# Row maxima of an edge list laid out by destination on TensorE instead of VectorE

**Profiler page.** The page is one execution under the profiler, slowest core; times in us unless marked ns, Lnnn a source line. Parts: engine busy times, 40 slices in busy tenths (PEclk is TensorE's granted clock), DMA queues, the critical chain, the costliest instruction groups (busy, mean ns, idle before and its releaser), DMA issues.

```text
span 7755.1 us, 171446 instructions
## 1 busy us (share of the span) xinstructions
PE 4767.6 (61%) x54765; PEld 4234.3 (55%) x54844; DVE 4537.4 (59%) x12020; ACT 2578.4 (33%) x8926; POOL 3450.1 (44%) x3472
## 2 busy tenths in 40 slices
PE   4555554556577777776646665666566566656665
PEld 3444444455436666665536655566566556555665
DVE  4555554444424444444147775777577757776776
ACT  1111111244410000000005653556365536554564
POOL 4777776644327766661004332343233323333332
PEclk6555556677656667676877776777677667766776
DMA  5111111255422222222543323232332333233332
GB/s 195 24 23 23 24 23 21 43 120 115 109 103 82 66 78 69 73 69 71 179 125 83 84 77 52 76 83 69 59 83 75 61 68 84 80 47 79 81 84 37
DMA packets 524391, 581.03 MB, mean 75 GB/s; under 512 B 333405, under 2 KB 404754, under 8 KB 501810
## 3 DMA queue, kind: packets, MB, share of 16 engines
q1 hardware_dynamic: 416434, 483.69, 20.5%
q0 software_dynamic: 107776, 95.21, 8.9%
HBM read 427.12 MB, written 151.50 MB: 75 GB/s over the span
## 4 chain that ended last, share of the span: by engine, by line
PE 26%; DVE 24%; issue 12%; DVEq 11%; ACT 9%; POOL 9%; DMA 7%; SPq 2%; ACTq 0%; POOLq 0%
ACT room L1345 6%; PE bank L1060 6%; POOL cells L763 6%; PE bank L1041 4%; DVE room L2036 3%; DVE acc L2062 3%; PE bank L1142 3%; DVE room L2047 2%; DVEq L2063 2%; POOL rows L783 2%; DMA room<-dense 2%; ACT rel_more L1362 2%; DVEq L1774 2%; DMA rows<-table,at 2%; PE bank L1071 1%
## 5 line engine op out<-in xcount | busy, mean ns | idle before, releaser
L783 POOL DMA_INDIRECT rows<-table,at x1600 | 1558.7, 974 | 2942.9 <-ACT at L1319 1633.7
L1142 PE MATMUL bank<-zp,pick 128*128 128x66 bf16 x27375 | 1071.9, 206 | 236.5 <-ACT room L1333 122.7
L1142 PEld LDWEIGHTS bank<-zp,pick 128*128 128x128 fp8e4 x27375 | 1054.2, 106 | 289.5 <-issue 282.0
L1345 ACT ACTIVATE room<-room,exE 128x64 f32<-128x64 f32 x4625 | 1124.9, 392 | 16.5 <-DVEq L2063 16.5
L763 POOL DMA_INDIRECT cells<-chunkA,chunk_at x806 | 842.1, 1045 | 396.4 <-issue 293.0
L1164 PE MATMUL bank<-rel_more,hot 128*128 128x162 f32 x2600 | 654.6, 439 | 266.1 <-ACT rel_more L1362 266.1
L1164 PEld LDWEIGHTS bank<-rel_more,hot 128*128 128x128 f32 x2600 | 620.5, 301 | 273.5 <-issue 144.2
L1116 PE MATMUL bank<-newmax,edge_y 128*128 128x2 f32 x540 | 131.8, 349 | 670.5 <-DVEq L2130 670.5
L1116 PEld LDWEIGHTS bank<-newmax,edge_y 128*128 128x128 f32 x540 | 120.2, 310 | 704.2 <-DVEq L2130 704.2
L2036 DVE TENSOR_TENSOR room<-room 128x1458 f32<-128x1458 f32 x625 | 461.9, 739 | 39.4
L1333 ACT COPY room<-bank 128x462 f32<-128x462 f32 x750 | 332.5, 508 | 350.8 <-PE bank L1142 349.9
(11 more groups left out here) (378 smaller groups left out, 9572.1 us busy)
## 6 DMA issues: line engine op xcount, KB each, us to landing
pick<-picks SPq DMA_DIRECT2D x150, 1168.0 KB, 6.8
room<-dense SPq DMA_DIRECT2D x75, 800.0 KB, 4.3
attrE<-attrs SPq DMA_DIRECT2D x125, 314.5 KB, 2.8
picks<-pick SPq DMA_DIRECT2D x25, 1168.0 KB, 4.5
rows<-table,at POOLq DMA_INDIRECT x1600
est<-sortedA SPq DMA_DIRECT2D x165, 150.0 KB, 5.0
dense<-room SPq DMA_DIRECT2D x25, 832.0 KB, 3.6
dense<-room SPq DMA_DIRECT2D x25, 768.0 KB, 3.6
```

Of the source, the lines that this page charges most:

```text
L783: nc.gpsimd.indirect_dma_start(buffer[:, t, 0:width], None, table, bass.IndirectOffsetOnAxis(ap=index[:, t:t + 1], axis=0)).then_inc(lande ...
L1142: mm = nc.tensor.matmul(unit_at[p][u][:, k * GW:(k + 1) * GW], pick[p][:, n, :], zp[:, t // RANKS * GROUP + half, part * GW:(part + 1) * G ...
L1345: ins = nc.scalar.activation(inner[:, 0:FEAT, t], rowsE[p][:, t, 0:FEAT], ACT.Copy, scale=exE[p][:, t * HEADS + 1:t * HEADS + 2])
```

**Starting point.**

| what | value |
|---|---|
| time, median of 3 executions | 7778.17 us (7776.28 to 7780.58) |
| the profiled execution: time | 7756.81 us |
| the profiled execution: span | 7755.1 us |
| PE busy | 4767.6 us, 61% |
| VectorE (DVE) busy | 4537.4 us, 59% |
| ScalarE (ACT) busy | 2578.4 us, 33% |
| GpSimd (POOL) busy | 3450.1 us, 44% |
| granted TensorE clock, mean | 0.68 of full speed |

**Computes.**

```python
def _gat_layer(x, src_f, dst_f, edge_attr_full, W, b, eW, eb, att):
    N = x.shape[0]
    C = EMB                                   # 64, HEADS = 2
    edge_emb = (edge_attr_full @ eW.T + eb).reshape(-1, HEADS, C)
    xt = x @ W
    x_j = xt[src_f].reshape(-1, HEADS, C) + edge_emb
    x_i = xt[dst_f].reshape(-1, HEADS, C)
    alpha = (jnp.concatenate([x_i, x_j], axis=-1) * att[None]).sum(-1)
    alpha = jax.nn.leaky_relu(alpha, NEG_SLOPE)
    amax = jax.ops.segment_max(alpha, dst_f, num_segments=N)[dst_f]
    ex = jnp.exp(alpha - amax)
    denom = jax.ops.segment_sum(ex, dst_f, num_segments=N)[dst_f] + 1e-16
    a = ex / denom
    out = jax.ops.segment_sum(x_j * a[..., None], dst_f, num_segments=N)
    return out.mean(axis=1) + b
```

**Change tried.** The list's rows used to be laid out by VectorE: `far` holds -1e30 wherever a row's destination is not this column, and `scored` is the one-hot tile times the row's maximum plus `far`; TensorE transposes `scored`. Now ScalarE writes `hotm`, the one-hot tile minus 1, in bf16, just ahead of its copy of `hotT`; TensorE sums two products into the same PSUM bank: `hotm` times an identity scaled by 2^100 (for both heads at once, 256 columns), and the row maxima, broadcast as the stationary operand, times the f32 identity (128 columns, one for each head and row tile). VectorE's `foreign` and the four layout instructions of `score` are gone; one signal instead of two is given in each direction.

```diff
-        scored = edge_y[:, 0:HEADS * Q * P].rearrange("p (h q e) -> p h q e", h=HEADS, q=Q)
-        far = sb("far", [P, Q, P])
+        hotm = sb("hotm", [P, Q, P], BF16)
+        big = sb("big", [P, P], BF16)
...
             def across(number):
+                pe.wait_ge(g_scored, number + 1)
+                by_head = across_at.rearrange("p (h q e) -> p h q e", h=HEADS, q=Q)
+                for q in range(Q):
+                    nc.tensor.matmul(by_head[:, :, q, :], hotm[:, q, :], big[:].unsqueeze(1).broadcast_to([P, HEADS, P]),
+                                     start=(q == 0), stop=False, skip_group_check=True)
                 for hd in range(HEADS):
-                    pe.wait_ge(g_scored, number * HEADS + (hd + 1))
                     for q in range(Q):
-                        dst = across_at[:, (hd * Q + q) * P:(hd * Q + q + 1) * P]
-                        mm = nc.tensor.transpose(dst, scored[:, hd, q, :], ident[:])
-                    mm.then_inc(g_across, 1)
+                        mm = nc.tensor.matmul(by_head[:, hd, q, :], row_max[:, q * 2 + hd:q * 2 + hd + 1].broadcast_to([P, P]),
+                                              ident[:], start=False, stop=(hd == HEADS - 1 and q == Q - 1),
+                                              skip_group_check=True)
+                mm.then_inc(g_across, 1)
...
-            def transposed(number):
+            def transposed(number, p):
                 act.wait_ge(g_T, number + 1)
+                nc.scalar.activation(hotm[:], hot[p][:], ACT.Copy, bias=-1.0)
                 nc.scalar.copy(hotT, turned_at).then_inc(g_Tc, 1)
...
+            V.tensor_scalar(big[:], ident[:], BIG, None, ALU.mult)
...
-                def foreign(step):
-                    for q in range(Q):
-                        V.tensor_scalar(far[:, q, :], iota_row[:], row_loc[:, bass.ds(step * Q + q, 1)],
-                                        FAR, ALU.not_equal, ALU.mult)
...
                     dve.drain()
-                    for hd in range(HEADS):
-                        for q in range(Q):
-                            ins = V.scalar_tensor_tensor(scored[:, hd, q, :], hot[p][:, q, :],
-                                                         row_max[:, q * 2 + hd:q * 2 + hd + 1], far[:, q, :],
-                                                         ALU.mult, ALU.add)
-                        ins.then_inc(g_scored, 1)
+                    dve.sem_inc(g_scored, 1)
...
-                    dve.wait_ge(g_across, number * HEADS + HEADS)
+                    dve.wait_ge(g_across, number + 1)
...
                     weigh(p)
-                    foreign(n + 1)
```

More of the change, by code:

```diff
@@ L29 @@
 FAR = -1.0e30
+BIG = 2.0 ** 100
 GROUP = 2
@@ L1355, in step @@
                     exponentials(steps + i * 2 + p, p)
-                    transposed(steps + i * 2 + (p + 1))
+                    transposed(steps + i * 2 + (p + 1), 1 - p)
                     if cells_too:
@@ L1370, in _ @@
                 kept(0, 0)
-                transposed(steps)
+                transposed(steps, 0)
                 with act.Fori(0, NB // 2) as i:
@@ L2186, in _ @@
                 blk = targets(0, 0)
-                foreign(0)
                 score(first, 0, l * (pairsA + 1) + 1, l * (pairsA + 1) + 1)
```

**Outcome.** New time over old: 1.0038, so close to no change.

The changed kernel took 7806.73 us (median of 7, 7797.93 to 7820.72) beside 7776.83 us (median of 7, 7773.1 to 7780.58) for the kernel before: ratio 1.0038, 95% interval 1.0026 to 1.0049, about 30 us slower. The profiled execution of the changed kernel has a span of 7799.4 us.

What follows compares the result with a forecast made beforehand. VectorE and ScalarE were taken to arrive together at VectorE's reduction, ScalarE's chain growing 0.3 us: 120 x 0.3 = 36 us, less some 10 us slack, plus about 4 us without cells, +30 us, 7808 us; range 7778 to 7832 us.

Steps and rivals of the forecast that it cites:

- The meeting point: VectorE's reduction at L2062, in steps with cells: both engines arrive together, so VectorE's saved 1.6 us a step can't be cashed.
- Its size: ScalarE's copy into hotm, at the head of its chain, lengthens that chain by about 0.3 us a step.
- The sum: Whole kernel: 120 x 0.3 = 36 us, less some 10 us, plus about 4 us, giving +30 us.
- steps with cells: 24 or 25 of 26 loop steps in each of five layers, also handling dense cells; 120 x 0.3 us charged.
- slack: Up to 0.1 us at the reduction in steps with cells, taking some 10 us off the 36 us.
- the ten steps without cells: Loop steps without dense cells: PE's longer layout may show, up to 1 us each, about 4 us in all.
- TensorE's layout: PE's layout from 5616.60: even at three times 0.63 us it ends before the reduction does, so hidden in steps with cells.
- The other way: More PE work keeps its clock up, shortening ScalarE's 51 matmuls: chain 1 us shorter, 7658 us; faster by over 0.2%: 0.11.

**Why the prediction was right.**

It forecast 7808 us in a range of 7778 to 7832, slower with a chance of 0.69; 7806.73 us was measured.

**The meeting point.** The prediction held that VectorE's 1.6 us a step, saved ahead of the reduction of the cells' second head, couldn't be cashed, because ScalarE's 37 scalings end at the same moment. In the changed kernel the reduction waits for them in all 120 steps, for 257.4 us (211.0 us in 97 by the profile's own count, and 46.4 us in 23 where it names no releaser but the scalings end 0.15 us before); before it was 15.1 us in 55. So VectorE's work fell by 195 us in the whole span, and its wait at this point grew by 242 us. Two runs show the tie from both sides. With 8 of the 37 scalings left out of the kernel before, which takes 1.9 us a step from ScalarE, the time fell by 16 us only; with both, the same 8 left out and the layout moved to TensorE, it fell by another 164 us. So the relief is real, and what hides it is ScalarE's arrival.

**The main cause of the loss.** It is the one instruction that the change gave ScalarE, the 128x256 copy of the one-hot tile minus 1 into bf16. Put alone into the kernel before, with nobody reading it, it made that kernel 34 us slower (ratio 1.0043, 1.0028 to 1.0057), as much as the whole change. With this tile written by VectorE instead, in the time that it has idle, and all else as changed, the time was 7768.81 us, ratio to before 0.9991 (0.9982 to 1.0001): 38 us less than the changed kernel, and the loss was gone.

**Its size.** The prediction took 0.3 us a step from a neighbour's start-to-start distance, not from that neighbour's duration. The copy's record lasts 0.42 us, and the next instruction starts 0.32 us after it; put alone into the kernel before, it lengthened the steps in the two halves of the unrolled loop by 0.31 and 0.23 us. The Trainium skill's page "ScalarE: Activation LUTs", section "What ACT_TABLE_LOAD costs", gives 186 ns plus 0.833 ns an element for an activation with immediate scale and bias, and an overlap of 93 ns between neighbours. By that an estimate is 399 ns long and 306 ns apart; the trace's 416 and 323 ns (medians of 135) agree within 6%.

**The sum.** For the steps with cells it had 120 x 0.3 = 36 us, less 10 us of slack: 26 us. Measured over the five stretches with cells: 25.5 us. The terms were a little less good than their sum. The copy alone lengthened these stretches by 32.0 us, so the slack took about 4 us of the 36 and not 10; the other 6.5 us were given back by the rest of the change, which the prediction had at nothing. That the two come to the 10 us is luck. (It also put the blocks 25.7 us apart, where the steps are 25.29 and 25.55 us; no term hangs on that.)

Some 4 us more were laid to TensorE's longer layout in the ten steps without cells. Measured between the starts of VectorE's reduction of the maxima by destination, these steps took 214.9 us before and 218.5 us after, 3.5 us more. But with the copy alone and TensorE's layout as before they took 218.6 us, and with the new layout and no copy on ScalarE 215.9 us. So the size was right, and the runs point to the copy and not to the layout; with one profiled execution of each, and 216.6 us in the kernel before with 8 scalings fewer, which changes nothing in these steps, that is not shown. That leaves under 1 us of the medians' difference, which isn't traced to a place. In the profiled pair the four passages between layers, in which most of these steps lie, are 10.1 us longer (582.4 for 572.3 us), but in the two other kernels without the copy on ScalarE they also took 576.7 and 577.2 us, so much of what can be read there is scatter.

**TensorE's layout.** The prediction let it grow to 1.9 us at most and still hid it in the steps with cells. It measured 1.3 us (5615.63 to 5616.91) where the transposes took 0.63, and its reader came nearly 4 us later, and at least 2.2 us later in each of the 120 steps. The kernel that kept this layout and had only the copy moved from ScalarE to VectorE has no loss, which shows it hidden.

**The other way.** Had more PE work kept the clock up, the 51 matmuls on ScalarE's chain would have become faster, and VectorE's relief would have come through. The condition did not come about. Of 119 steps in each trace, the median for these 51 was 2.96 us before and after. In the windows around one group of each (first before, then changed; columns PE, PEld, DVE, ACT and POOL busy, then granted clock, DMA share, GB/s) the granted clock was 0.50, the lower level of 1.2 GHz, in both:

```profile
5601.00:5603.90 2.90, 2.90 (x52) 2.90 (x52) 2.90 (x3) 1.59 (x4) 0.00 (x0) 0.50 0.00 0
5600.20:5603.10 2.90, 2.88 (x52) 2.90 (x52) 2.90 (x3) 1.58 (x4) 0.00 (x0) 0.50 0.00 0
```

Over the whole span the mean was 0.680 and 0.679.

**Not foreseen.** Besides the copy, the change shortens the chain a little: VectorE's reduction of the maxima by destination starts 0.08 us after the addition ahead of it, where it was 0.16 us before, in each of the 120 steps, so about 10 us less in all. Set beside the kernel with the copy alone, all the rest of the change is worth 6.5 us in the steps with cells. That this gap makes up most of it is argued, not shown.

**What to carry to other kernels.**

Where two engines reach a meeting point together, taking work from one is worth little until the other is shortened too (here 16 us of a possible 230 when it was taken from ScalarE, and 6 us, within the scatter, when it was taken from VectorE), and work added to one, to ScalarE here, is paid nearly in full (32 us in the steps with cells for 120 copies of 0.32 us). Read the release of the instruction at the meeting point and the end of both chains ahead of it before moving work, and ask of each helper instruction on which engine's chain it lands: here the copy cost 34 us on ScalarE, and with the same tile written by VectorE, relieved of its layout, the kernel was no slower than before. Price an added instruction by the distance between the starts of its neighbours (0.32 us here), not by the length of its record (0.42 us).

**What the runs showed of the hardware.**

- The length of the step differs between the halves of an unrolled loop, with the same instructions in both: 25.29 and 25.55 us before. With ScalarE's scalings cut by 1.9 us a step and VectorE alone holding the step, it was 24.96 and 25.57 us, so ScalarE's scalings are not the reason. What is was not tried.
- What lies ahead of the first reduction of the attention layers is nearly all code that no kernel here changed, and it took 4102.5 us in the profiled execution of before and 4111.4, 4118.3, 4122.7, 4120.1 and 4111.1 us in those of the five other kernels. The loops with cells of the five layers, in contrast, lie within 0.4 to 0.6 us of each other in each execution, of about 600. A difference of 0.3% is better read from the stage that changed than from the spans.
- The same two f32 matmuls on 2 columns (L1123, four records) took 1.01 or 1.02 us in 102 of the changed kernel's 135 steps and 0.61 us in 13. Windows around four of them, the first and the last in steps with cells (PE busy, PEld, DVE, ACT, POOL, then the granted clock, DMA share, GB/s):

```profile
5621.70:5623.20 1.50, 1.01 (x4) 0.93 (x4) 0.62 (x4) 0.20 (x1) 0.00 (x0) 0.50 0.00 0
4734.50:4736.00 1.50, 0.61 (x4) 0.52 (x4) 0.71 (x4) 0.20 (x1) 1.20 (x2) 1.00 1.08 23
4750.80:4752.30 1.50, 1.01 (x4) 0.93 (x4) 0.46 (x4) 0.20 (x1) 0.00 (x0) 0.50 0.00 0
5253.20:5254.70 1.50, 0.61 (x4) 0.52 (x4) 0.35 (x3) 0.20 (x1) 0.00 (x0) 0.78 0.00 0
```

The granted clock was 0.50 (1.2 GHz) in the first, after TensorE had been idle for 5.28 us, and 1.00 (2.4 GHz) in the second, after 1.36 us. But it was 0.50 in the third too, after 1.35 us, and the matmuls of the fourth were as fast as those of the second after 3.53 us (0.78 is the mean of that window). So the length of the pause just ahead doesn't tell the level by itself. The 51 matmuls on ScalarE's chain come soon after such a pause, and the change left their 2.96 us as they were.
